# Three edits in a fused decoder kernel: an opening with split bias rows, two experts' first layer as F32R products of parts, and a reordered rotary opening

## The chip, the cores and the metric

The kernel runs on the 8 NeuronCores of one Trainium2 chip, two dies of four cores. Each core has a matrix engine (TensorE, PE in the profile; its weight loads are PEld), a vector engine (VectorE, DVE), an activation engine (ScalarE, ACT), a general engine (GpSimd, POOL) and an engine that issues transfers (SyncE, SP). The batch of 32 sequences is split over the cores, 4 sequences to each; the cores do not talk to each other. The metric is the device time in microseconds (us) of the slowest core.

## The reference, cut to what matters

Two decoder layers on `x` (32 x 64 x 128) with a context of the same shape; 16 heads of 8. After every sublayer: residual and layer norm. All in float32.

```python
x = norm(x + linear_attention(x))                 # A: phi(q) (phi(k)^T v) / sums, phi = elu + 1
x = norm(x + cross_attention(x, context, causal)) # B
x = norm(x + experts(x))                          # C: 2 shared experts, 4 routed, best 2 by a softmax gate
x = norm(x + rotary_attention(x))                 # D: rope on q and k, causal
x = norm(x + cross_attention(context, key mask))  # E: with relative position bias
x = norm(x + last_expert(x))                      # F: one expert, gelu, times its softmax probability
# experts, for each e:  relu(x @ w1[e] + b1[e]) @ w2[e] + b2[e],   w1: 128 x 512, w2: 512 x 128
# rope:  y * cos + turned(y) * sin, the turned projection is computed with turned weights
```

## The kernel before, in words

A core holds its 256 tokens as two tiles of 128. All weights are loaded once into SBUF by transfers that SyncE issues in a fixed order at the start. Every engine runs a list of instructions in program order, written out by hand; semaphores tie the lists together. So an instruction can be late because its data are late or because the one ahead of it on its engine waits.

*Opening (sublayer A).* `lin_project` on TensorE first runs `START_FILL` products of zeros (`keep_busy`), then four groups: the bias of the keys as a product of a row of ones (L327), the bias of the values (L329), the keys (L334) and the values (L337). The bias rows lie in `row`, of which only partition 0 holds data; GpSimd clears all 900 columns (L1359), then SyncE loads partition 0 (L287). ScalarE makes `exp_k` and `relu_k`, VectorE `v_ones` and `phi_k`, then TensorE `lin_state` (L350).

*Feed-forward C.* The 6 experts are cut into 24 blocks of 128 hidden columns. A block has a first-layer product into one of three banks (`hidden_half` for one token tile, L593; `hidden` for both, 256 columns, L602), ScalarE's relu (L867) and a second-layer product for each tile (`output`, L618), three blocks behind. Blocks 8 to 19 (experts 2 to 4 of `w_ff`, routed ones) go through `hidden`. VectorE meanwhile works out the gate (`gate_step`) and adds up the sums (L1201 to L1211); TensorE waits for `s_gate` and `s_sum_C` where it uses a bank again. GpSimd adds the relative bias and the key mask of layer E (`add_key_mask`, L1354).

*Rotary opening (D).* For each token tile TensorE opens the banks with the rows of bias (`open_rotated`, L423), projects keys and queries, plain and turned (`project_rotated`, L400), VectorE multiplies with cos and sin (`rope_products`) and adds (`rope_sum`, L1078). ScalarE and GpSimd spread the keys over heads (`mask_keys`, L819, and `mask_turned_keys`, L1345). Then causal masks (`masks`, L380) and scores (`scores`, L441), then maximum, subtraction and exponential.

Of the kernel before, what the change touches and what calls it, by code (L numbers as in the profile page):

```python
# [39 lines left out]
START_FILL = 7  # L40
# [6 lines left out]
KEYS_ACT = 4  # L47
# [3 lines left out]
def _columns(widths):  # L51
# [23 lines left out]
    ("D_bq", D), ("D_bk", D), ("D_bq_turned", D), ("D_bk_turned", D)])  # L75

# [28 lines left out]
def build(nc, x, xT_in, ctxT_in, pack_a, pack_b, pack_c, rows, w_experts, b2_rows, rel_table, key_mask, out):  # L105
    with ExitStack() as ctx:
# [70 lines left out]
        base_e = sb("base_e", [P, T, NR])  # L177
        minus_mean, gate_centred, turned_y = sb("minus_mean", [P, P]), sb("gate_centred", [P, NR]), sb("turned_y", [P, P])
# [43 lines left out]
        s_sum_F = sem("s_sum_F")  # L222
        s_minus_mean, s_centred_mm, s_centred, s_turned_sum_mm, s_turned_sum = names(
# [44 lines left out]
        SHARED_SUM = NE + 2  # L268
        SUMS = SHARED_SUM + NE
# [44 lines left out]
        def _(pe):  # L314
# [6 lines left out]
            def lin_project():  # L321

                pe.wait_ge(s_nothing, 1)
                keep_busy(ps_s[1][1], START_FILL)
                pe.wait_ge(s_rows, 16)
                for t in range(T):
                    pe.matmul(ps_t[t][:, 0:D], ones, R("bkv_lin")[:, 0:D], start=True, stop=False)  # L327
                for t in range(T):
                    pe.matmul(ps_s[1][0][:, t * D:(t + 1) * D], ones, R("bkv_lin")[:, D:], start=t == 0, stop=False,  # L329
                              skip_group_check=True)  # L330
                pe.wait_ge(s_pa_first, 16)
                pe.wait_ge(s_xT_in, 16)
                for t in range(T):
                    pe.matmul(ps_t[t][:, 0:D], xT_0[:, tok(t)], A("wkv_lin")[:, 0:D], start=False, stop=True)\  # L334
                        .then_inc(s_lin_kv, 1)
                for t in range(T):
                    mm = pe.matmul(ps_s[1][0][:, t * D:(t + 1) * D], xT_0[:, tok(t)], A("wkv_lin")[:, D:], start=False,  # L337
                                   stop=True, skip_group_check=True)
# [403 lines left out]
        def _(act):  # L742
# [72 lines left out]
            def mask_keys(t):  # L815

                act.wait_ge(s_rope_k, t + 1)
                for i in range(KEYS_ACT):
# [3 lines left out]
                last.then_inc(s_kh_act, 1)  # L822
# [119 lines left out]
            take_xT(2, 0)  # L942
            take_xT(2, 1)
            for t in range(T):
                mask_keys(t)
# [15 lines left out]
        def _(dve):  # L961
            def lin_features():
                dve.wait_ge(s_lin_kv, T + 1)
# [3 lines left out]
                for t in range(T):  # L967
                    dve.wait_ge(s_lin_exp, t + 1)
                    dve.scalar_tensor_tensor(phi_k[:, t, :], exp_k[:, t, :], 1.0, relu_k[:, t, :], ALU.min, ALU.add)\
                        .then_inc(s_phi_k, 1)  # L970
# [227 lines left out]

            def shared_bias():
# [54 lines left out]

            dve.memset(eps[:], EPS).then_inc(s_eps, 1)
# [44 lines left out]
        def _(pool):  # L1300
# [58 lines left out]
            pool.memset(row[:], 0.0).then_inc(s_row_zero, 1)  # L1359
# [134 lines left out]
```

## Time and profile before

| | |
|---|---|
| time before | 90.83 us, median of two runs (90.44 and 91.23) |
| the profiled execution's own time | 89.48 us |
| its span, slowest core (core 3) | 87.4 us; the eight cores 86.3 (core 2) to 87.4 |
| granted TensorE clock | 0.988 on cores 1 and 3, 1.000 on the others |
| busy: TensorE, its loads, VectorE, ScalarE, GpSimd | 77.1, 58.8, 54.5, 50.0, 24.0 us |

The profile is of one execution on the slowest core. A duration is that of an instruction from its start to its end in the engine's pipeline; for TensorE, whose records overlap, the pace is the distance from one start to the next. An F32 product stands in the trace as two loads and two records. What an engine waited for stands behind its row in square brackets.

### The profile page before, as it was taken

The numbers are of one execution on the slowest core, as the hardware profiler recorded it, in microseconds if no ns is written. First come the engines' busy times: TensorE is split into PE (matmuls) and PEld (weight loads), VectorE is DVE, ScalarE is ACT, GpSimd is POOL, SyncE is SP. The second block draws the span as 40 slices with busy tenths as digits, with TensorE's granted clock in tenths as the row PEclk, the third lists the DMA queues.
The fourth block names the chain that finished last, engine by engine and source line by source line (L and its number), as shares of the span: only waits on it lengthen the run. The fifth ranks groups of instructions, "written<-read, shape, count | busy, mean of one in ns | idle before, by whom it ended". The sixth has DMA issues, their size and how long they took to land.

```text
span 87.4 us, 1896 instructions; the slowest of 8 cores (86.3 to 87.4 us)
## 1 busy us (share of the span) xinstructions
PE 77.1 (88%) x697; PEld 58.8 (67%) x697; DVE 54.5 (62%) x163; ACT 50.0 (57%) x132; POOL 24.0 (27%) x33
## 2 busy tenths in 40 slices
PE   5998996979969999999999889979998899989910
PEld 2496462327759999999999777327793337979900
DVE  0203899798852129489014387699774898755770
ACT  4107056659537648755554616868947288837670
POOL 7501138200001299000000024889000000108820
PEclk9999999999999999999999999999999999999995
DMA  0789899999998200000000000000000000000002
GB/s 12 149 185 224 191 272 301 308 315 319 268 172 207 75 0 0 4 0 0 0 8 0 0 0 0 0 0 8 0 0 0 0 0 8 0 0 0 0 0 60
DMA packets 3193, 6.74 MB, mean 77 GB/s; under 512 B 369, under 2 KB 1777, under 8 KB 3186
## 3 DMA queue, kind: packets, MB, share of 16 engines
q1 hardware_dynamic: 2898, 6.44, 29.3%
q10 hardware_dynamic: 288, 0.20, 0.7%
q8 instruction: 5, 0.08, 0.4%
q14 instruction: 2, 0.02, 0.1%
HBM read 6.50 MB, written 0.13 MB: 76 GB/s over the span
## 4 chain that ended last, share of the span: by engine, by line
PE 62%; DVE 22%; ACT 6%; POOL 3%; issue 3%; ACTq 0%; POOLq 0%; DVEq 0%
PE ps_s L441 7%; PE ps_s L618 7%; PE ps_s L602 6%; PE ps_s L593 6%; DVE row_max L1083 6%; PE ps_s L318 4%; PE ps_m L618 4%; PE ps_m L482 4%; DVE shifted L1097 2%; PE ps_t L455 2%; ACT probs L827 2%; PE ps_m L493 2%; PE ps_t L618 2%; POOL g_exp L1320 2%; DVE x_new L1038 2%
## 5 line engine op out<-in xcount | busy, mean ns | idle before, releaser
L867 ACT ACTIVATE shifted<-ps_s,pc 128x128 f32<-128x128 f32 (+1 forms) x44 | 16.5, 395 | 9.6 <-PE ps_s L593 4.9
L1303 POOL TENSOR_TENSOR rstd<-var_eps,minus_half 128x1 f32<-128x1 f32 x7 | 4.1, 584 | 48.2 <-DVE var_eps L1031 48.2
L593 PE MATMUL ps_s<-xT,w_ff 128*128 128x128 f32 x64 | 11.3, 279 | 0.0
L593 PEld LDWEIGHTS ps_s<-xT,w_ff 128*128 128x128 f32 x64 | 9.1, 192 | 0.2 <-ACT shifted L867 0.2
L618 PE MATMUL ps_s<-w_ff,shifted 128*128 128x128 f32 x48 | 8.7, 282 | 0.0
L1083 DVE TENSOR_REDUCE row_max<-ps_s 128x16 f32<-128x1024 f32 x6 | 7.3, 1224 | 1.9 <-PE ps_s L441 1.7
L1097 DVE TENSOR_TENSOR shifted<-ps_s,row_max 128x512 f32<-128x512 f32 x12 | 7.7, 686 | 0.2
L618 PEld LDWEIGHTS ps_s<-w_ff,shifted 128*128 128x128 f32 x48 | 7.2, 191 | 0.3
L602 PE MATMUL ps_s<-xT,w_ff 128*128 128x256 f32 x24 | 7.2, 380 | 0.0
L827 ACT ACTIVATE probs<-shifted 128x512 f32<-128x512 f32 x9 | 5.5, 630 | 2.6 <-DVE shifted L1097 2.5
L455 PEld LDWEIGHTS ps_t<-pa,probs 128*128 128x128 f32 x36 | 3.8, 140 | 4.3 <-ACT probs L827 4.2
L455 PE MATMUL ps_t<-pa,probs 128*128 128x128 f32 x36 | 5.7, 286 | 1.0 <-ACT probs L827 0.6
L441 PE MATMUL ps_s<-k_heads_B,qT 64*64 64x512 f32 x32 | 4.8, 610 | 0.8 <-DVE k_heads_B L1045 0.5
L618 PE MATMUL ps_t<-w_ff,shifted 128*128 128x128 f32 x32 | 5.2, 289 | 0.3 <-ACT shifted L867 0.3
L1354 POOL TENSOR_TENSOR rel_keys<-rel,key_neg 128x1024 f32<-128x1024 f32 x2 | 4.7, 2377 | 1.7 <-DMA rel<-in_rel_table 1.7
L618 PEld LDWEIGHTS ps_m<-w_ff,shifted 128*128 128x128 f32 x32 | 4.8, 191 | 0.4
L618 PE MATMUL ps_m<-w_ff,shifted 128*128 128x128 f32 x32 | 4.9, 274 | 0.0
L318 PE MATMUL ps_s<-nothing 128*128 128x512 bf16 x10 | 4.0, 557 | 0.9 <-POOL nothing L1358 0.9
L618 PEld LDWEIGHTS ps_t<-w_ff,shifted 128*128 128x128 f32 x32 | 4.3, 190 | 0.7 <-ACT shifted L867 0.6
L846 ACT COPY probsT<-ps_t 128x512 f32<-128x512 f32 x6 | 3.5, 586 | 0.5 <-PE ps_t L455 0.2
L1336 POOL TENSOR_TENSOR k_heads_B<-kT_E,pa 128x2048 f32<-128x2048 f32 x1 | 3.6, 3632 | 0.4 <-DVE qkT L1078 0.4
L1038 DVE TENSOR_SCALAR x_new<-ps_m,mean_var,rstd 128x128 f32<-128x128 f32 x6 | 2.4, 408 | 2.1 <-ACT rstd L794 1.3
(199 smaller groups left out, 162.1 us busy)
## 6 DMA issues: line engine op xcount, KB each, us to landing
w_ff<-in_w_experts SPq DMA_DIRECT2D x7, 512.0 KB, 11.5
pc<-in_pack_c SPq DMA_DIRECT2D x1, 606.0 KB, 9.5
rel<-in_rel_table SPq DMA_DIRECT2D x2, 256.0 KB, 17.4
b<-in_b_rows SPq DMA_DIRECT2D x1, 448.0 KB, 17.1
pb<-in_pack_b SPq DMA_DIRECT2D x1, 289.5 KB, 5.4
pa<-in_pack_a SPq DMA_DIRECT2D x1, 140.0 KB, 4.0
pb<-in_pack_b SPq DMA_DIRECT2D x1, 128.5 KB, 3.7
xT<-in_xT SPq DMA_DIRECT2D x1, 128.0 KB, 2.9
```

Source lines behind the costliest of these rows:

```text
L318: pe.matmul(bank_[:], nothing[:].broadcast_to([P, P]), nothing[:].broadcast_to([P, 512]), start=True, stop=True)
L441: mm = pe.matmul(ps_s[t][half][batch(b), :], q[rows_, batch(b)], k_heads[lay.name][rows_, t * BT + b, :, :], start=False, stop=True, skip_ ...
L455: mm = pe.transpose(ps_t[half][:, i * P:(i + 1) * P], probs[:, t, first:first + 2, :], ident)
L593: pe.matmul(h_bank[(mine - 1) % 3][:, tok(t)], w1(expert(f, j), j % FB), xT[:, 1 + 3 * f, tok(t)], start=True, stop=True).then_inc(s_mm1, 1)
L602: pe.matmul(h_bank[(step(0, j) - 1) % 3][:, 0:N], w1(e, j % FB), xT[:, 1, :], start=True, stop=True)\
L618: pe.matmul(acc_bank[group][t][:, t * D:(t + 1) * D], h[:, (f * C_BLOCKS + j) % RING, tok(t)], w2(e, j % FB), start=first and f == 0 and ( ...
L827: act.activation(probs[:, t, some, :], shifted[:, t, some, :], ACT.Exp, scale=HD**-0.5 if lay is not LAYER_E else 1.0).then_inc(s_exp, 1)
L867: act.activation(h[:, k % RING, some], bank_[:, some], ACT.Relu if f == 0 else ACT.Gelu, bias=W("C_b1" if f == 0 else "F_b1")[:, j:j + 1]) ...
L1038: dve.tensor_scalar(x_new[:, n, t, :], y, mean_var[:, t, 0:1], rstd[:, t, :], ALU.subtract, ALU.mult)\
L1083: dve.tensor_reduce(row_max[:, t, :], ps_s_tile[t][:].rearrange("p (h k) -> p h k", k=S), AX.X, ALU.max)\
L1097: dve.tensor_tensor(shifted[:, t, some, :], ps_s[t][half][:].rearrange("p (h k) -> p h k", k=S), row_max[:, t, some].unsqueeze(2).broadcas ...
L1354: pool.tensor_tensor(rel_keys[:, t, :, :], rel[:], key_neg[:, t, :].unsqueeze(1).broadcast_to([P, H, S]), ALU.add)\
```

## The change

Three edits, at three places of the program.

*Opening.* The bias rows come in two transfers: the first 384 columns (ones and the biases of keys and values), cleared by VectorE, and the other 516, cleared by GpSimd. There is one fill less. The product that brings the value bias moves behind the value projection, and VectorE makes `phi_k` before it copies the values. TensorE before (`row` holds the bias rows, `pa` the projection weights):

```order
L318 MATMUL ps_s<-nothing 128x512 x6
L327 MATMUL ps_t<-row 128x128 [waits s_rows]
L327 MATMUL ps_t<-row 128x128
L329 MATMUL ps_s<-row 128x128 x2
L334 MATMUL ps_t<-pa,xT 128x128 [waits s_xT_in,s_pa_first]
L334 MATMUL ps_t<-pa,xT 128x128
L337 MATMUL ps_s<-pa,xT 128x128 x2
L341 MATMUL ps_m<-xT,pa 128x256 [waits s_pa_q]
```

and in the change:

```order
L325 MATMUL ps_s<-nothing 128x512 x5
L334 MATMUL ps_t<-row 128x128 [waits s_rows_first]
L334 MATMUL ps_t<-row 128x128
L338 MATMUL ps_t<-pa,xT 128x128 [waits s_xT_in,s_pa_first]
L338 MATMUL ps_t<-pa,xT 128x128
L341 MATMUL ps_s<-pa,xT 128x128 x2
L344 MATMUL ps_s<-row 128x128 x2
L348 MATMUL ps_m<-xT,pa 128x256 [waits s_pa_q]
```

The keys' projection now comes directly behind its bias, the values' bias last.

*Feed-forward C.* For the experts 3 and 4 of `w_ff` (routed ones) VectorE splits the first-layer weights and the input into a rounded part of type F32R (`w_hi`, `x_hi`) and the rest (`w_lo`, `x_lo`), and `hidden` forms three products into the same bank. GpSimd's `add_key_mask` waits until the splits are done. VectorE around the splits in the change; before, `g_max` followed directly on `x_new`:

```order
L1056 TENSOR_SCALAR x_new<-ps_m,mean_var,rstd 128x128 [waits s_rstd_power]
L1218 CAST w_hi<-w_ff 128x512 [waits s_w_in3]
L1220 TENSOR_TENSOR w_lo<-w_ff,w_hi 128x512 [waits s_w_hi]
L1218 CAST w_hi<-w_ff 128x512 [waits s_w_in4]
L1220 TENSOR_TENSOR w_lo<-w_ff,w_hi 128x512 [waits s_w_hi]
L1225 CAST x_hi<-xT 128x128 [waits s_xT]
L1227 TENSOR_TENSOR x_lo<-xT,x_hi 128x128 [waits s_x_hi]
L1225 CAST x_hi<-xT 128x128 [waits s_xT]
L1227 TENSOR_TENSOR x_lo<-xT,x_hi 128x128 [waits s_x_hi]
L1166 TENSOR_REDUCE g_max<-ps_m 128x2 [waits s_gate_mm]
```

Eight operations stand between the norm and the gate, and the last two wait for the second tile's `xT`.

*Rotary opening.* On TensorE the masks of the first tile move up behind the first tile's projections, and both openings of the second tile come before its transpose. TensorE before, from the second tile's opening to the scores:

```order
L423 MATMUL ps_m<-row 128x128 [waits s_sum_C1,s_rows]
L423 MATMUL ps_m<-row 128x128
L375 MATMUL ps_t<-pa,x_new 128x128 [waits s_x]
L423 MATMUL ps_s<-row 128x128 [waits s_sum_C1,s_rows]
L423 MATMUL ps_s<-row 128x128
L400 MATMUL ps_m<-xT,pc 128x128 [waits s_xT]
L400 MATMUL ps_m<-xT,pc 128x128
L400 MATMUL ps_s<-xT,pc 128x128 [waits s_xT]
L400 MATMUL ps_s<-xT,pc 128x128
L380 MATMUL ps_s<-causal,id 128x512 x2
L441 MATMUL ps_s<-k_heads_D,qkT 64x512 [waits s_kh_pool,s_kh_act,s_rope_q]
```

and in the change:

```order
L387 MATMUL ps_s<-causal,id 128x512 x2
L430 MATMUL ps_m<-row 128x128 [waits s_sum_C1,s_rows]
L430 MATMUL ps_m<-row 128x128
L430 MATMUL ps_s<-row 128x128 [waits s_sum_C1,s_rows]
L430 MATMUL ps_s<-row 128x128
L382 MATMUL ps_t<-pa,x_new 128x128 [waits s_x]
L407 MATMUL ps_m<-xT,pc 128x128 [waits s_xT]
L407 MATMUL ps_m<-xT,pc 128x128
L407 MATMUL ps_s<-xT,pc 128x128 [waits s_xT]
L407 MATMUL ps_s<-xT,pc 128x128
L448 MATMUL ps_s<-k_heads_D,qkT 64x512 [waits s_kh_pool,s_kh_act,s_rope_q]
```

The masks (`causal`) no longer stand between projections and scores. ScalarE's list changes with it: three of the first tile's four key masks come before the second tile's `xT`. VectorE takes both rotary sums of the second tile ahead of the maximum, the query sum first; the one that stood behind the first maximum is gone from there.

```diff
-START_FILL = 7
+START_FILL = 6
-KEYS_ACT = 4
+KEYS_ACT, MASK_SPLIT = 4, 3
+FIRST_ROW = ROWS["bkv_lin"].stop
+        w_hi, w_lo = (sb(n, [P, 2, F], F32R) for n in ("w_hi", "w_lo"))
+        x_hi, x_lo = (sb(n, [P, N], F32R) for n in ("x_hi", "x_lo"))
+        SPLIT = (NS + 1, NS + 2)
@@ sync
-            sp.wait_ge(s_row_zero, 1)
-            sp.dma_start(row[0:1, :], rows).then_inc(s_rows, 16)
+            sp.wait_ge(s_row_first_zero, 1)
+            sp.dma_start(row[0:1, 0:FIRST_ROW], rows[:, 0:FIRST_ROW]).then_inc(s_rows_first, 16)
             sp.dma_start(pa[:, FIRST_A:SECOND_A], pack_a[:, FIRST_A:SECOND_A]).then_inc(s_pa_q, 16)
             sp.dma_start(pa[:, SECOND_A:], pack_a[:, SECOND_A:]).then_inc(s_pa, 16)
+            sp.wait_ge(s_row_zero, 1)
+            sp.dma_start(row[0:1, FIRST_ROW:], rows[:, FIRST_ROW:]).then_inc(s_rows, 16)
@@ tensor, hidden(j)
                 pe.wait_ge(s_h, step(0, j) - 3)
+                if e in SPLIT:
+                    n, block_ = SPLIT.index(e), slice(j % FB * P, (j % FB + 1) * P)
+                    to = h_bank[(step(0, j) - 1) % 3][:, 0:N]
+                    pe.wait_ge(s_w_lo, n + 1)
+                    pe.wait_ge(s_x_lo, T)
+                    pe.matmul(to, w_hi[:, n, block_], x_hi[:], start=True, stop=False)
+                    pe.matmul(to, w_lo[:, n, block_], x_hi[:], start=False, stop=False)
+                    pe.matmul(to, w_hi[:, n, block_], x_lo[:], start=False, stop=True).then_inc(s_mm1, 1)
+                    return
                 pe.matmul(h_bank[(step(0, j) - 1) % 3][:, 0:N], w1(e, j % FB), xT[:, 1, :], start=True, stop=True)\
                     .then_inc(s_mm1, 1)
@@ tensor, body
             project_rotated(0, 1)
+            masks(LAYER_D, 0)
             open_rotated(1, 0)
+            open_rotated(1, 1)
             turn_x(2, 1)
-            open_rotated(1, 1)
             project_rotated(1, 0)
             project_rotated(1, 1)
-            masks(LAYER_D, 0)
@@ scalar, body
             take_xT(2, 0)
+            mask_keys(0, range(0, MASK_SPLIT))
             take_xT(2, 1)
-            for t in range(T):
-                mask_keys(t)
+            mask_keys(0, range(MASK_SPLIT, KEYS_ACT))
+            mask_keys(1, range(0, KEYS_ACT))
@@ vector
+            def split_weight(e):
+                n = SPLIT.index(e)
+                dve.wait_ge(s_w_in[e], 16)
+                dve.tensor_copy(w_hi[:, n, :], w_ff[:, e, 0:F]).then_inc(s_w_hi, 1)
+                dve.wait_ge(s_w_hi, n + 1)
+                dve.tensor_tensor(w_lo[:, n, :], w_ff[:, e, 0:F], w_hi[:, n, :].bitcast(F32), ALU.subtract)\
+                    .then_inc(s_w_lo, 1)
...
+            dve.memset(row[:, 0:FIRST_ROW], 0.0).then_inc(s_row_first_zero, 1)
...
             attention_body(LAYER_B)
+            for e in SPLIT:
+                split_weight(e)
+            for t in range(T):
+                split_input(t)
...
             rope_products(1, 0)
+            rope_products(1, 1)
+            rope_sum(1, 1)
             rope_sum(1, 0)
-            rope_products(1, 1)
@@ vector, attention_body
-                    if lay is LAYER_D and t == 0:
-                        rope_sum(1, 1)
@@ gpsimd
                 pool.wait_ge(s_rel, 16 * BT)
+                pool.wait_ge(s_x_lo, T)
```

## Rows read from the trace of the kernel before

**Rows 1.** The page's chain of waits: each engine's share of the span.

```profile
PE 62%; DVE 22%; ACT 6%; POOL 3%; issue 3%; ACTq 0%; POOLq 0%; DVEq 0%
```

**Rows 2.** Timeline, opening: start us, us, engine, line, operation, tiles, count.

```profile
0.75 0.85 POOL L1359 MEMSET row<- 128x900 f32 x1
...
0.88 3.17 PE L318 MATMUL ps_s<-nothing 128*128 128x512 bf16 x7 [0.88 <-POOL nothing L1358]
...
1.63 0.30 SPq L287 DMA_DIRECT2D row<-in_rows  x1
...
3.85 0.93 PEld L327 LDWEIGHTS ps_t<-row 128*128 128x128 f32 x4 [0.71 <-DMA row<-in_rows]
...
5.72 1.06 PE L334 MATMUL ps_t<-pa,xT 128*128 128x128 f32 x4
...
6.57 0.72 PE L337 MATMUL ps_s<-pa,xT 128*128 128x128 f32 x4
...
7.13 0.60 PE L341 MATMUL ps_m<-xT,pa 128*128 128x256 f32 x2
7.33 0.42 DVE L964 COPY v_ones<-ps_s 128x256 f32<-128x256 f32 x1 [3.08 <-PE ps_s L337]
...
8.10 0.52 PE L350 MATMUL ps_s<-v_ones,phi_k 64*128 64x144 f32 x4 [0.37 <-DVE phi_k L969]
```

**Rows 3.** Timeline of core 2, TensorE, in the same place.

```profile
4.70 0.62 PE L329 MATMUL ps_s<-row 128*128 128x128 f32 x4
5.15 0.61 PE L334 MATMUL ps_t<-pa,xT 128*128 128x128 f32 x4
```

**Rows 4.** Timeline of TensorE in feed-forward C.

```profile
37.14 0.60 PE L602 MATMUL ps_s<-xT,w_ff 128*128 128x256 f32 x2
37.57 0.61 PE L618 MATMUL ps_m<-w_ff,shifted 128*128 128x128 f32 x4
38.02 0.60 PE L602 MATMUL ps_s<-xT,w_ff 128*128 128x256 f32 x2
```

**Rows 5.** Chain in order of time, at layer D's masks: start us, us, what.

```profile
54.42 0.43 PE ps_s L380 x2
```

**Rows 6.** Timelines of GpSimd and VectorE in feed-forward C [idle before, releaser].

```profile
30.33 4.72 POOL L1354 TENSOR_TENSOR rel_keys<-rel,key_neg 128x1024 f32<-128x1024 f32 x2 [1.73 <-DMA rel<-in_rel_table]
...
32.16 0.17 DVE L1150 TENSOR_REDUCE g_max<-ps_m 128x2 f32<-128x8 f32 x1 [3.12 <-PE ps_m L558]
...
36.46 0.49 DVE L1211 SCALAR_TENSOR_TENSOR y_C<-ps_s,y_C 128x128 f32<-128x128 f32 x2 [1.06 <-PE ps_s L618]
...
43.49 0.61 DVE L1211 SCALAR_TENSOR_TENSOR y_C<-ps_m,g_weights,y_C 128x128 f32<-128x128 f32 x2 [2.19 <-PE ps_m L618]
46.38 0.61 DVE L1211 SCALAR_TENSOR_TENSOR y_C<-ps_s,g_weights,y_C 128x128 f32<-128x128 f32 x2 [2.28 <-PE ps_s L618]
```

**Rows 7.** Line L1206: its instructions, duration min/median/max in ns.

```profile
L1206 DVE SCALAR_TENSOR_TENSOR y_C<-b_sum,x_new x2: 279/1306/2334, 32.9 to 35.1; 128x128 f32<-128x128 f32 x2
```

**Rows 8.** Groups by line and shape, VectorE: count, busy us, mean ns, idle before.

```profile
L1090 DVE COPY ps_s<-rel_keys 128x512 f32<-128x512 f32 x1 | 0.7, 689 | 0.0
```

**Rows 9.** Timeline of the rotary opening.

```profile
51.98 0.29 DVE L1078 TENSOR_TENSOR qkT<-rotating 128x128 f32<-128x128 f32 x1
...
52.95 0.27 ACT L798 COPY xT<-ps_t 128x128 f32<-128x128 f32 x1 [2.42 <-PE ps_t L375]
53.11 1.28 ACT L819 ACTIVATE k_heads_D<-qkT,pa 128x128 f32<-128x128 f32 x4
...
54.01 0.42 DVE L1071 TENSOR_TENSOR rotating<-ps_m,pc 128x256 f32<-128x256 f32 x1 [0.43 <-PE ps_m L400]
...
54.80 1.28 ACT L819 ACTIVATE k_heads_D<-qkT,pa 128x128 f32<-128x128 f32 x4 [0.41 <-DVE qkT L1078]
...
56.30 1.13 ACT L759 COPY v_heads_D<-ps_t 64x128 f32<-64x128 f32 x4 [0.23 <-PE ps_t L408]
...
58.09 1.17 ACT L827 ACTIVATE probs<-shifted 128x512 f32<-128x512 f32 x2 [0.65 <-DVE shifted L1097]
```

More of the change, by code:

```diff
@@ L222, in build @@
         s_sum_F = sem("s_sum_F")
+        s_w_hi, s_w_lo, s_x_hi, s_x_lo = names("w_hi", "w_lo", "x_hi", "x_lo")
         s_minus_mean, s_centred_mm, s_centred, s_turned_sum_mm, s_turned_sum = names(
@@ L324, in lin_project @@
                 keep_busy(ps_s[1][1], START_FILL)
-                pe.wait_ge(s_rows, 16)
+                pe.wait_ge(s_rows_first, 16)
                 for t in range(T):
                     pe.matmul(ps_t[t][:, 0:D], ones, R("bkv_lin")[:, 0:D], start=True, stop=False)
-                for t in range(T):
-                    pe.matmul(ps_s[1][0][:, t * D:(t + 1) * D], ones, R("bkv_lin")[:, D:], start=t == 0, stop=False,
-                              skip_group_check=True)
                 pe.wait_ge(s_pa_first, 16)
@@ L336, in lin_project @@
                 for t in range(T):
-                    mm = pe.matmul(ps_s[1][0][:, t * D:(t + 1) * D], xT_0[:, tok(t)], A("wkv_lin")[:, D:], start=False,
+                    pe.matmul(ps_s[1][0][:, t * D:(t + 1) * D], xT_0[:, tok(t)], A("wkv_lin")[:, D:], start=t == 0,
+                              stop=False, skip_group_check=True)
+                for t in range(T):
+                    mm = pe.matmul(ps_s[1][0][:, t * D:(t + 1) * D], ones, R("bkv_lin")[:, D:], start=False,
                                    stop=True, skip_group_check=True)
@@ L813, in take_q, with mask_keys @@
                     act.copy(qT[:, t, :], ps_m[t][:, 0:P]).then_inc(s_q, 1)
-            def mask_keys(t):
+            def mask_keys(t, some):
                 act.wait_ge(s_rope_k, t + 1)
-                for i in range(KEYS_ACT):
+                for i in some:
                     last = act.activation(k_heads["D"][:, t * BT:(t + 1) * BT, i, :],
@@ L821, in mask_keys @@
                                           scale=A("half_mask")[:, i:i + 1])
-                last.then_inc(s_kh_act, 1)
+                if i == KEYS_ACT - 1:
+                    last.then_inc(s_kh_act, 1)
             def exponentiate(lay, t, half):
@@ L942, in _ @@
             take_xT(2, 0)
+            mask_keys(0, range(0, MASK_SPLIT))
             take_xT(2, 1)
-            for t in range(T):
-                mask_keys(t)
+            mask_keys(0, range(MASK_SPLIT, KEYS_ACT))
+            mask_keys(1, range(0, KEYS_ACT))
             for t in range(T):
@@ L962, in lin_features @@
             def lin_features():
+                for t in range(T):
+                    dve.wait_ge(s_lin_exp, t + 1)
+                    dve.scalar_tensor_tensor(phi_k[:, t, :], exp_k[:, t, :], 1.0, relu_k[:, t, :], ALU.min, ALU.add)\
+                        .then_inc(s_phi_k, 1)
                 dve.wait_ge(s_lin_kv, T + 1)
@@ L966, in lin_features @@
                     .then_inc(s_v_lin, 1)
[L967 to L970, printed above, removed]
             def lin_queries():
@@ L1197, in router_weight, with split_input @@
                     .then_inc(s_gate, 1)
+            def split_weight(e):
[5 more added lines that the diff above has]
+                    .then_inc(s_w_lo, 1)
+            def split_input(t):
+                dve.wait_ge(s_xT, normed(1, t))
+                dve.tensor_copy(x_hi[:, tok(t)], xT[:, 1, tok(t)]).then_inc(s_x_hi, 1)
+                dve.wait_ge(s_x_hi, t + 1)
+                dve.tensor_tensor(x_lo[:, tok(t)], xT[:, 1, tok(t)], x_hi[:, tok(t)].bitcast(F32), ALU.subtract)\
+                    .then_inc(s_x_lo, 1)
             def shared_bias():
@@ L1286, in _ @@
             attention_body(LAYER_B)
+            for e in SPLIT:
+                split_weight(e)
+            for t in range(T):
+                split_input(t)
             for n in range(2):
@@ L1358, in _ @@
             pool.memset(nothing[:], 0.0).then_inc(s_nothing, 1)
-            pool.memset(row[:], 0.0).then_inc(s_row_zero, 1)
+            pool.memset(row[:, FIRST_ROW:], 0.0).then_inc(s_row_zero, 1)
             pool.memset(minus_half[:], -0.5).then_inc(s_minus_half, 1)
```

8 lines of the change are left out of this document (4 added, 4 removed).

## The prediction

> **What bounds the kernel now.** I read the chain of waits first. TensorE holds 62% of it, VectorE 22%, ScalarE 6% [rows 1]: a gain counts mostly where it is on TensorE, elsewhere where the handover between engines ends last. So I took the places that the change touches in order of time, on core 3, the slowest.
>
> *Opening.* TensorE runs seven fills from 0.88; the weight load of L327 starts at 3.85 [rows 2]. It waited for the `row` transfer, which SyncE issues at 1.63 because GpSimd clears all 900 columns from 0.75 to 1.60. Then four groups of four 128-column records follow without a gap: L334 at 5.72 and L337 at 6.57 are 0.85 apart, 0.21 for a record, the 1.2 GHz level; L337 takes 0.56 to the next line, so the step to 2.4 GHz falls inside it [rows 2]. VectorE copies `v_ones` from 7.33 to 7.75, does `phi_k` behind it, and TensorE goes on at 8.10 [rows 2]. On core 2 a group takes only 0.45 (4.70 to 5.15) [rows 3]: there the step came some 2 us earlier, which is most of why core 3 is the slowest.
>
> *Feed-forward C.* Records end where the next begin: L602 at 37.14, L618 at 37.57, L602 at 38.02 [rows 4]. A 256-column first-layer product costs 0.435, four L618 records 0.45, that is 0.11 for a load and a 128-column record. No wait of TensorE shows. VectorE idles 3.12 before `g_max` at 32.16, and 2.19 and 2.28 before two sums [rows 6].
>
> *Rotary opening.* ScalarE copies `xT` of the second tile at 52.95; its two sets of masks start at 53.11 and 54.80, the value copies at 56.30, the first exponential at 58.09 [rows 9].
>
> **The change, part by part.** The sum is made against the profiled execution, 89.48 us with a span of 87.4; it lies 1.35 below the median of the two runs shown, 90.83. I carry the difference over to the median.
>
> *1. Opening: -0.45.* VectorE now clears the first 384 columns as its first work, at about 0.80. GpSimd's pace (0.85 for 900) would give 0.36, so SyncE issues the short transfer at about 1.2 instead of 1.63. Six fills end 0.43 to 0.45 before seven (3.17 for seven [rows 2]). L334, the ones product, should start at 3.45 to 3.6, 0.25 to 0.4 earlier. The step to 2.4 GHz I leave where it was, near 6.85: the fourth group then runs nearly all at 1.2 GHz and ends near 6.9 instead of 7.13, only 0.2 earlier. The second half is the order: keys are projected before the value bias, so `phi_k` is done while the values are still on TensorE, and `v_ones` arrives last. Before, 0.35 passed from its end (7.75) to TensorE (8.10); now one handover, some 0.1: 0.25 more. From 8.10 to attention B each step waits for the one before it, so I carry the 0.45 through. Bounds: 0 (the step comes later by as much) and -0.7 (0.43 and 0.25 whole). The second `row` transfer is one issue more on SyncE, 0.30 [rows 2], ahead of all that is queued behind it, but that queue starts 0.4 earlier: nothing lands later.
>
> *2. Products of parts: TensorE -0.83.* Eight first-layer products of 256 columns (experts 3 and 4) become 24 products of 256 columns. No row shows the type F32R, so its price needs bounds. The low one: the mask product L380, of one part on either side, takes 0.43 for two of 512 columns [rows 5], 0.11 for 256. The high one: F32 itself, 0.435; it leaves two records of 0.217 for 256 columns [rows 4], each at half the masks' pace, so four streams. VectorE rounds the parts so that one stream does. I take 0.11, by the mask row, since a load and a record also fit into 0.11 in L618: 3 x 0.11 = 0.33 for a block against 0.435, eight times, 0.83. Bounds for a block: 0.33 and 1.30.
>
> One page of the Trainium skill speaks against this part (TensorE: Matmul & The Clock Gate, The mechanism in Part 3): in the runs behind it a weight load overlaps running matmuls only where the row groups differ. These products use all rows, and a block has three loads where F32 has two. The L618 records use all rows too, and at 0.11 for load and record together they do not bear the rule out here. What it would do is rival D.
>
> *3. Splits on VectorE: 0 on the path.* Two casts and two subtractions of 512 columns at about 0.69 (the 512-column copy [rows 8]) and four operations of 128 columns at about 0.28 (the undisturbed one of L1206 [rows 7]) are 3.9. They can start when `x_new` of the second tile is done, 3.12 before 32.16, at 29.04, and end near 33.0. Behind them `g_max` comes 0.9 later. The first split product replaces the L602 of 37.14: 4 us of cover. `add_key_mask` on GpSimd now waits for the splits: 30.33 to 35.05 [rows 6] becomes about 33.0 to 37.7. It holds VectorE up: of two equal L1206 operations the first, inside GpSimd's work, took 2.33, the second 0.28 [rows 7]. So L1206 would end near 38.1 and the shared sums (36.46 to 36.95 [rows 6]) near 38.6, 1.65 later. Cover: the 2.19 before the sum of 43.49, less the 0.73 that TensorE has gained by then (seven of eight blocks), 1.46; the 0.2 left over goes into the 2.28 before 46.38. TensorE's own wait for the shared sums stands behind the eighth block (37.14 and seven times 0.88, less what is gained: 42 at the earliest). Nothing is on the path, but most of the cover is used.
>
> *4. Rotary opening: -0.1.* TensorE loses the masks (0.43 [rows 5]) between projections and scores, and VectorE has no `rope_sum(1, 1)` between maximum and subtraction. But ScalarE pays: three masks (1.28 for four, 0.32 each) now stand before the copy of `xT`. They start when the key sum ends, 51.98 + 0.29 = 52.27 [rows 9]; the copy starts near 53.25, 0.3 later. VectorE then does both products and the query sum before the key sum, 0.42 and up to 0.29 more. So the second set of masks starts near 55.75 instead of 54.80. The value copies follow without the former gap (54.80 + 1.28 to 56.30): 55.75 + 1.28 + 1.13 gives 58.16, a little less as ScalarE's instructions overlap, against 58.09. ScalarE then ends last, and what TensorE and VectorE won waits for it; a little may be left for the second tile. Bounds: -0.7 (masks and sum whole) and +0.3.
>
> Sum: -0.45 - 0.83 - 0.1 = -1.38. Profiled execution 88.1; median 90.83 - 1.38 = 89.45.
>
> **Rivals.**
> *A, the forecast*, 66%: 89.4.
> *B, the clock takes the opening back*, 10%: with one fill less the step to 2.4 GHz comes later by as much. For it: the cores' steps lie 2 us apart [rows 2, 3]. Against: TensorE is busy from 0.88 either way. 90.83 - 0.93 = 89.9.
> *C, VectorE becomes the bound of feed-forward C*, 6%: if GpSimd's work and VectorE hold each other up by another 2 us, the 1.46 and 2.28 do not cover it, and up to the 0.83 is lost: 90.3.
> *D, each product costs 0.22*, 6%: two streams, or 0.11 of load that does not hide before 0.11 of stream. 3 x 0.22 - 0.435 = 0.225, eight times, +1.8; with the other terms 92.1. Against it the pace of L618 [rows 4]. The page's rule on loads is 2 of these 6%.
> *E, slower*, 5%: F32R streams as F32 does, 0.435 a product in TensorE's queue, eight times 0.87 more, +6.9; 97.2. It decides for the stage from 0.145 a product (0.435 / 3), for the whole from 0.168 (0.55 more over 24 products). For it: no row shows the type. Against it: the mask row [rows 5].
> *F, the rotary opening gives its 0.7 whole*, 7%: if ScalarE's masks and copies overlap more than the rows show. 88.85.
>
> **Numbers.** The likeliest is 89.4. Medians of runs that lie 0.8 apart (90.44 and 91.23) add about 0.4 to each case, and term 1 has 0.3 either way. 88.3 to 90.8 takes in A, B, C and F and leaves out D, E and tails. Two per cent, about what a measurement of this kernel can tell from no change, is 1.8 us: faster than 89.0 asks for F or the better end of A, 0.25; slower than 92.65 are E and part of D, 0.08; the rest is 0.67.
>
> **What would show it.** In the profile of the changed kernel: the ones product at 3.45 to 3.6 and the state products at 7.6; a start to start of 0.11 in L614, L615 and L616; `rel_keys` from about 33 and no wait of TensorE for `w_lo` or `x_lo`; in layer D scores that come earlier relative to the norm before them, and a first exponential that does not. The prediction is wrong if a split product takes over 0.145, if TensorE waits in feed-forward C, or if the exponentials of layer D move by more than 0.3 relative to that norm.

## The result, and the profile after

The changed kernel takes 88.3 us, median of 11 runs (87.93 to 90.71). Beside it the kernel before took 89.51, median of 10 (88.73 to 91.23); the ratio is 0.9875, 95% interval 0.9842 to 0.9908. The prediction had said 89.4 against 90.83, a ratio of 0.985 (89.45 unrounded). The absolute number came out 1.1 lower mainly because the two runs of before that it started from are among the slower ones: their 90.83 became 89.51 with eight more. So 88.3 is the very end of the stated range (88.3 to 90.8): how narrowly it held was decided by luck, by which two runs of before were at hand, and not by the steps of the sum. Measured by ratio, the forecast gain was 1.5% and the measured one is 1.25%. Ratios and mean spans leave out the executions that ran in the chip's slower state (three of twelve of the changed kernel, the profiled one counted in).

The page of the changed kernel (its slowest core, core 2): the span, the busy rows of TensorE and VectorE, and the engines' shares of the chain of waits:

```profile
span 86.0 us, 1926 instructions; the slowest of 8 cores (84.8 to 86.0 us)
...
PE 75.7 (88%) x702; PEld 58.7 (68%) x704; DVE 59.9 (70%) x172; ACT 49.9 (58%) x132; POOL 23.8 (28%) x33
...
PE 59%; DVE 20%; ACT 11%; issue 4%; POOL 4%; ACTq 0%; POOLq 0%
```

VectorE's busy time rises from 54.5 to 59.9, yet its share of the chain falls from 22% to 20% [rows 1], and no split stands among the pieces of the chain: the added work is not on it. Of the 5.4, the eight operations of the splits are 3.2 and one sum that GpSimd's addition now holds up 1.9 (`b_sum`, 2.29 where it was 0.39). ScalarE's share rises from 6% to 11%.

**Stretches.** One kind of instruction cuts the program into comparable pieces: VectorE's normalisation, whose rows write `x_new`. In the changed kernel, second token tile, before feed-forward C, after it, after layer D, and at the end (timeline, VectorE):

```profile
28.05 0.41 DVE L1056 TENSOR_SCALAR x_new<-ps_m,mean_var,rstd 128x128 f32<-128x128 f32 x1 [0.69 <-POOL rstd L1340]
...
50.98 0.34 DVE L1056 TENSOR_SCALAR x_new<-y_C,mean_var,rstd 128x128 f32<-128x128 f32 x1
...
66.20 0.41 DVE L1056 TENSOR_SCALAR x_new<-ps_m,mean_var,rstd 128x128 f32<-128x128 f32 x1 [0.66 <-ACT rstd L810]
...
83.71 0.35 DVE L1056 TENSOR_SCALAR x_new<-y_F,mean_var,rstd 128x128 f32<-128x128 f32 x1 [0.42 <-ACT rstd L810]
```

50.98 - 28.05 is stretch C (22.93), 66.20 - 50.98 stretch D (15.22), 83.71 - 66.20 stretch E-F (17.51). These differences agree within 0.03 on nearly all eight cores, while the start of the first normalisation (first tile, behind layer A) varies by over a microsecond with the moment at which a core's clock rises. From there to the start of stretch C it is 15.55 in every kernel. Medians over the eight cores, us:

| kernel | first normalisation | C | D | E-F |
|---|---|---|---|---|
| before | 12.41 | 23.56 | 15.32 | 17.51 |
| changed | 11.79 | 22.93 | 15.21 | 17.52 |
| e1_opening | 11.59 | 23.56 | 15.32 | 17.51 |
| e2_products | 12.38 | 22.95 | 15.32 | 17.88 |
| e3_rotary | 12.06 | 23.56 | 15.20 | 17.51 |
| e4_no_pool_wait | 12.23 | 24.01 | 15.21 | 17.52 |
| e5_halves | 11.72 | 25.47 | 15.21 | 17.52 |
| e6_two_products | 12.04 | 21.98 | 15.20 | 17.51 |
| e7_key_sum_first | 11.66 | 22.94 | 16.62 (three cores 15.45) | 17.51 |
| e8_three_experts | 11.87 | 22.63 | 15.21 | 17.51 |
| e9_three_timed | 11.86 | 22.64 | 15.20 | 17.51 |
| e10_dummy | 12.11 | 22.95 | 15.32 | 17.52 |

So the gain is 0.63 in C, 0.11 in D, and the opening. For the opening one profile each is too little. Over all profiled kernels, the first normalisation starts at 11.83 in the mean of 64 cores with the new opening and at 12.27 of 32 cores without: 0.44 earlier, standard error 0.10. Together 1.18. As a check, the mean span over all cores is 86.60 in 26 executions of the kernel before (those that ran beside the first four experiments) and 85.49 in 9 of the changed kernel, 1.11 less; these did not run side by side.

*Opening*, timeline of core 2, where the clock rises late:

```profile
0.88 0.38 DVE L1286 MEMSET row<- 128x384 f32 x1 [0.88 <-PEq L1521]
...
1.28 0.30 SPq L292 DMA_DIRECT2D row<-in_rows  x1
...
3.30 0.93 PEld L334 LDWEIGHTS ps_t<-row 128*128 128x128 f32 x4 [0.58 <-DMA row<-in_rows]
...
5.17 1.06 PE L341 MATMUL ps_s<-pa,xT 128*128 128x128 f32 x4
...
6.03 0.96 PE L344 MATMUL ps_s<-row 128*128 128x128 f32 x4
...
6.82 0.60 PE L348 MATMUL ps_m<-xT,pa 128*128 128x256 f32 x2
7.02 0.42 DVE L986 COPY v_ones<-ps_s 128x256 f32<-128x256 f32 x1 [0.83 <-PE ps_s L344]
...
7.50 0.52 PE L357 MATMUL ps_s<-v_ones,phi_k 64*128 64x144 f32 x4
```

Against [rows 2]: the issue 1.28 (1.63), the first load 3.30 (3.85), L348 at 6.82 (7.13), and now 0.06 from the end of `v_ones` (7.44) to TensorE instead of 0.35. From L341 to L344 is 0.86, from L344 to L348 0.79: the clock rises inside L344 (the trace records the granted clock of 1.00 from 6.74 on), about where core 3 had it before (6.80).

One core can't show that the shorter fill left the clock alone, but all of them can. The recorded rise lies between 3.5 and 6.9 on the 96 profiled cores, at 5.14 in the mean of the 64 with the new opening and at 5.18 of the 32 without, the standard error of the difference being 0.22. A straight line of the first normalisation against the moment of the rise, with a step between the two openings, puts the step at 0.42 (standard error 0.03): at an equal rise, the new opening is that much earlier.

*Feed-forward C*, TensorE's records and two of its loads, core 2:

```profile
36.47 0.36 PE L614 MATMUL ps_s<-x_hi,w_hi 128*128 128x256 f32 x1
36.67 0.28 PE L615 MATMUL ps_s<-x_hi,w_lo 128*128 128x256 f32 x1
36.79 0.28 PE L616 MATMUL ps_s<-x_lo,w_hi 128*128 128x256 f32 x1
36.91 0.61 PE L634 MATMUL ps_m<-w_ff,shifted 128*128 128x128 f32 x4
37.27 0.36 PE L614 MATMUL ps_s<-x_hi,w_hi 128*128 128x256 f32 x1
...
36.56 0.19 PEld L615 LDWEIGHTS ps_s<-x_hi,w_lo 128*128 128x128 f32 x1
36.68 0.19 PEld L616 LDWEIGHTS ps_s<-x_lo,w_hi 128*128 128x128 f32 x1
```

A block takes 0.80 (36.47 to 37.27) instead of 0.88 [rows 4], and L615, L616 and L634 follow each other at 0.12. L614's record begins 0.20 ahead of L615's, while the four L634 records still run; less their 0.45 [rows 4], three products take 0.35. VectorE and GpSimd in the same place:

```profile
28.37 0.42 DVE L1218 CAST w_hi<-w_ff 128x512 fp32r<-128x512 f32 x1
...
31.21 0.29 DVE L1227 TENSOR_TENSOR x_lo<-xT,x_hi 128x128 fp32r<-128x128 f32 x1
...
31.64 4.72 POOL L1392 TENSOR_TENSOR rel_keys<-rel,key_neg 128x1024 f32<-128x1024 f32 x2 [3.63 <-issue]
31.86 2.29 DVE L1232 TENSOR_TENSOR b_sum<-b 128x128 f32<-128x128 f32 x1
...
36.64 0.48 DVE L1242 SCALAR_TENSOR_TENSOR y_C<-ps_s,y_C 128x128 f32<-128x128 f32 x2
...
42.36 0.61 DVE L1242 SCALAR_TENSOR_TENSOR y_C<-ps_m,g_weights,y_C 128x128 f32<-128x128 f32 x2 [0.90 <-PE ps_m L634]
45.16 0.61 DVE L1242 SCALAR_TENSOR_TENSOR y_C<-ps_s,g_weights,y_C 128x128 f32<-128x128 f32 x2 [2.20 <-PE ps_s L634]
```

The waits of 2.19 and 2.28 [rows 6] have become 0.90 and 2.20. VectorE still waits for TensorE, not TensorE for it: the one wait of TensorE in this stretch is 0.3 for ScalarE, as before.

*Rotary opening*, ScalarE and the sums it waits for:

```profile
51.10 0.99 ACT L835 ACTIVATE k_heads_D<-qkT,pa 128x128 f32<-128x128 f32 x3 [1.77 <-DVE qkT L1096]
...
53.98 0.49 DVE L1096 TENSOR_TENSOR qkT<-rotating 128x128 f32<-128x128 f32 x2
54.51 1.28 ACT L835 ACTIVATE k_heads_D<-qkT,pa 128x128 f32<-128x128 f32 x4 [1.94 <-DVE qkT L1096]
...
55.69 1.11 ACT L775 COPY v_heads_D<-ps_t 64x128 f32<-64x128 f32 x4
...
56.83 1.15 ACT L844 ACTIVATE probs<-shifted 128x512 f32<-128x512 f32 x2
```

The first exponential starts 5.85 after the norm (50.98); before it was 5.90 (58.09 [rows 9] less 52.19). The wait of 0.65 for VectorE [rows 9] is gone: ScalarE runs from the masks to the exponential without a gap and ends last.

### The profile page after: what moved, and what is told of

Its sections match the earlier page's. It is cut to its first block, busy times and chain, and to the rows that moved or that the text cites. A ratio compares the mean times of both kernels' runs of the same rounds, so it can differ in the third digit from the quotient of the medians.

```text
span 86.0 us, 1926 instructions; the slowest of 8 cores (84.8 to 86.0 us)
## 1 busy us (share of the span) xinstructions
PE 75.7 (88%) x702; PEld 58.7 (68%) x704; DVE 59.9 (70%) x172; ACT 49.9 (58%) x132; POOL 23.8 (28%) x33
## 4 chain that ended last, share of the span: by engine, by line
PE 59%; DVE 20%; ACT 11%; issue 4%; POOL 4%; ACTq 0%; POOLq 0%
PE ps_s L634 7%; PE ps_s L600 6%; PE ps_m L489 5%; PE ps_s L448 4%; PE ps_m L634 4%; PE ps_s L325 4%; DVE row_max L1101 3%; ACT k_heads_D L835 3%; PE ps_t L462 2%; ACT probs L844 2%; PE ps_m L500 2%; PE ps_s L618 2%; PE ps_t L634 2%; POOL g_exp L1357 2%; DVE shifted L1115 2%
## 5 line engine op out<-in xcount | busy, mean ns | idle before, releaser
L884 ACT ACTIVATE shifted<-ps_s,pc 128x128 f32<-128x128 f32 (+1 forms) x44 | 16.6, 396 | 8.9 <-PE ps_s L600 4.8
L634 PE MATMUL ps_s<-w_ff,shifted 128*128 128x128 f32 x48 | 8.7, 281 | 0.0
L634 PEld LDWEIGHTS ps_s<-w_ff,shifted 128*128 128x128 f32 x48 | 7.1, 191 | 0.2
L634 PE MATMUL ps_t<-w_ff,shifted 128*128 128x128 f32 x32 | 5.2, 289 | 0.3 <-ACT shifted L884 0.3
L634 PE MATMUL ps_m<-w_ff,shifted 128*128 128x128 f32 x32 | 4.8, 274 | 0.0
L835 ACT ACTIVATE k_heads_D<-qkT,pa 128x128 f32<-128x128 f32 x8 | 2.7, 394 | 3.7 <-DVE qkT L1096 3.7
L634 PEld LDWEIGHTS ps_t<-w_ff,shifted 128*128 128x128 f32 x32 | 4.3, 190 | 0.7 <-ACT shifted L884 0.6
L634 PEld LDWEIGHTS ps_m<-w_ff,shifted 128*128 128x128 f32 x32 | 4.3, 190 | 0.1
L1041 DVE BATCH_NORM_STATS2 stats<-ps_m 128x6 f32<-128x128 f32 x6 | 1.8, 299 | 3.0 <-PE ps_m L500 2.8
```

The source lines that it names most:

```text
L634: pe.matmul(acc_bank[group][t][:, t * D:(t + 1) * D], h[:, (f * C_BLOCKS + j) % RING, tok(t)], w2(e, j % FB), start=first and f == 0 and ( ...
L835: last = act.activation(k_heads["D"][:, t * BT:(t + 1) * BT, i, :], qkT[:, t, 1, :].rearrange("p (b s) -> p b s", b=BT), ACT.Copy, scale=A ...
L884: act.activation(h[:, k % RING, some], bank_[:, some], ACT.Relu if f == 0 else ACT.Gelu, bias=W("C_b1" if f == 0 else "F_b1")[:, j:j + 1]) ...
```

## The experiments

My theory was the prediction's sum, now by stretches; the rivals are in each expectation. The first four take the change apart.

**e1_opening**: the kernel before with the new opening alone.

```diff
-START_FILL = 7
+START_FILL = 6
...
+            sp.dma_start(row[0:1, 0:FIRST_ROW], rows[:, 0:FIRST_ROW]).then_inc(s_rows_first, 16)
...
+            dve.memset(row[:, 0:FIRST_ROW], 0.0).then_inc(s_row_first_zero, 1)
```

> The kernel before with the opening alone (short row transfer, one fill less, new order). Theory (the parts add up, each by what its stage shows): on a core with a late step to 2.4 GHz the state products start near 7.5 instead of 8.1, everything behind is 0.5 to 0.6 earlier, time 0.55 us lower, ratio 0.993 to 0.995. Rival (the clock gives it back: the step comes later by as much): state products of the slowest core at 7.9 or later, time lower by 0.2 at most, ratio 0.998 to 1.0.

Measured: 88.95 against 89.57, ratio 0.9928 (0.989 to 0.9967); the mean span of its cores is 86.20 against 86.60. That is the theory's case: the rival's 0.998 lies outside the interval. All stretches after the opening are those of before, so the 0.40 lies in the opening and none of it is given back later.

**e2_products**: the kernel before with the products of parts, their splits and GpSimd's wait alone.

```diff
+                    pe.matmul(to, w_hi[:, n, block_], x_hi[:], start=True, stop=False)
+                    pe.matmul(to, w_lo[:, n, block_], x_hi[:], start=False, stop=False)
+                    pe.matmul(to, w_hi[:, n, block_], x_lo[:], start=False, stop=True).then_inc(s_mm1, 1)
...
+                pool.wait_ge(s_x_lo, T)
```

> The kernel before with the products of parts alone (splits on VectorE, GpSimd's wait included). Theory: eight blocks of 0.80 instead of 0.88, 0.62 us lower from the first split product to the next norm, ratio 0.992 to 0.994. Rival (VectorE's lateness takes some back): less than 0.3 lower at the norm behind feed-forward C, ratio 0.997 or more.

Measured: 89.99 against 89.57, ratio 0.9988 (0.994 to 1.0036). By that number the rival won. The table says otherwise: stretch C falls to 22.95 as in the changed kernel, but E-F, which this edit does not touch, is 0.37 longer, on all eight cores. It is lost in one place, ahead of VectorE's last sum (core 0, whose products for that sum begin at 81.22 and take 1.11):

```profile
82.81 0.35 DVE L1274 SCALAR_TENSOR_TENSOR y_F<-ps_t,g_probs,x_new 128x128 f32<-128x128 f32 x1 [0.42 <-DVE g_probs L1209]
```

In the changed kernel the same two rows stand 0.05 apart (82.11 to 82.16). One thing that differs is that the whole change has one more instruction ahead on VectorE (the clearing of `row`). That became e10. Also, core 2 alone lost 0.97 more at 28 us (below).

**e3_rotary**: the kernel before with the rotary order alone.

```diff
+            masks(LAYER_D, 0)
             open_rotated(1, 0)
+            open_rotated(1, 1)
             turn_x(2, 1)
...
+            mask_keys(0, range(0, MASK_SPLIT))
             take_xT(2, 1)
...
+            rope_products(1, 1)
+            rope_sum(1, 1)
             rope_sum(1, 0)
-            rope_products(1, 1)
```

> The kernel before with the rotary opening reordered alone. Theory (ScalarE ends last and keeps what TensorE and VectorE won): counted from the second tile's norm, the first exponential moves by less than 0.1, the second tile's by 0.2 earlier, the heads' transpose by less than 0.1; ratio 0.998 to 1.001. Rival (masks and sum leave the path whole): 0.4 to 0.7 earlier, ratio 0.992 to 0.996.

Measured: 89.12 against 89.57, ratio 0.9939 (0.9905 to 0.9973): the rival's number. By the stretches it is 0.12: the first exponential comes at 5.85 instead of 5.90, the second tile's at 8.23 instead of 8.47, and D ends 0.12 earlier on every core; nothing else moves. The mean span of all cores fell by 0.27 (86.60 to 86.33), the slowest core by more. Some 0.15 of the mean span (its standard error is 0.06) and 0.4 of the time stay unexplained. This edit touches nothing ahead of the first normalisation, where the cores of one kernel differ by over 1 us; chance there could do it, but no run shows that.

**e4_no_pool_wait**: the changed kernel without GpSimd's wait for the splits.

```diff
-                pool.wait_ge(s_x_lo, T)
```

> The changed kernel without GpSimd's wait for the splits, so that its additions of the key mask run from about 30.2 as before, at the same time as the splits. Theory (a VectorE operation with two SBUF inputs stands still while GpSimd's addition runs): the two subtractions of the input end 3 to 4 us later, near 35; g_max and with it ScalarE's exponential of the gate come late, TensorE waits in feed-forward C for about 1 to 2 us; ratio to the kernel before 0.998 to 1.01. Rival (the splits have cover enough): no wait of TensorE, ratio 0.986 to 0.990 as the changed kernel.

Measured: 89.28, ratio 0.9972 (0.9943 to 1.0002). C takes 24.01 on every core, 1.08 more than with the wait and 0.45 more than before the change. The size is the theory's, the path is not. Timeline of core 7:

```profile
29.08 4.67 POOL L1391 TENSOR_TENSOR rel_keys<-rel,key_neg 128x1024 f32<-128x1024 f32 x2 [2.42 <-DMA rel<-in_rel_table]
29.15 2.38 DVE L1225 CAST x_hi<-xT 128x128 fp32r<-128x128 f32 x1
...
31.56 2.34 DVE L1227 TENSOR_TENSOR x_lo<-xT,x_hi 128x128 fp32r<-128x128 f32 x1
...
34.08 0.29 DVE L1227 TENSOR_TENSOR x_lo<-xT,x_hi 128x128 fp32r<-128x128 f32 x1
...
34.68 0.21 ACT L929 ACTIVATE g_exp<-g_shifted 128x8 f32<-128x8 f32 x1 [1.74 <-DVE g_shifted L1167]
34.79 1.72 ACT L884 ACTIVATE shifted<-ps_s,pc 128x256 f32<-128x256 f32 x4
35.30 0.70 PE L618 MATMUL ps_s<-xT,w_ff 128*128 128x256 f32 x2 [0.80 <-ACT shifted L884]
...
36.20 0.36 PE L614 MATMUL ps_s<-x_hi,w_hi 128*128 128x256 f32 x1
```

The two operations of the first tile's input that run beside GpSimd's two additions take 2.38 and 2.34 instead of 0.22 and 0.29. But `x_lo` is done at 34.37, 1.8 before the first split product. What is late is the gate, queued behind the splits on VectorE: ScalarE waits 1.74 for its shift, the ReLUs (L884) stand behind that exponential on ScalarE, and TensorE waits 0.80 at L618, an F32 product, for a hidden bank that the ReLU has not emptied. A wait for x_lo on TensorE never appears.

**e5_halves** prices a product of parts by its load.

```diff
-                    pe.matmul(to, w_hi[:, n, block_], x_hi[:], start=True, stop=False)
...
+                    for t in range(T):
+                        pe.matmul(to[:, tok(t)], w_hi[:, n, block_], x_hi[:, tok(t)], start=True, stop=False)
...
```

> The changed kernel, but each of the three products of parts is given as two products of 128 columns, so that a block of the two split experts loads six weights instead of three for the same columns. All times from the start of the second tile's normalisation before feed-forward C to that of the second tile's after it (23.56 us in the kernel before, 22.93 in the changed one, the same on every core within 0.03). Theory: a product of parts costs what its weight load and record cost, 0.117 to 0.12 us start to start, whatever its columns; six then take 0.70 to 0.72 instead of 0.36, so a block takes 1.15 instead of 0.80 and the stretch 22.93 + 8 x 0.35 = 25.7. Rival 1: the columns set the pace (256 columns at 2.4 GHz are 0.107): the stretch stays 22.9 to 23.2. Rival 2: with 128 columns a product of parts falls to the F32 pace and more, 0.2 or above each: 26.5 or more.

Measured: C 25.47, eight blocks longer by 2.54, so 0.32 a block for three more products, 0.106 each. TensorE, core 0:

```profile
36.43 0.28 PE L615 MATMUL ps_s<-x_hi,w_hi 128*128 128x128 f32 x1
36.54 0.28 PE L616 MATMUL ps_s<-x_hi,w_lo 128*128 128x128 f32 x1
...
36.76 0.66 PE L636 MATMUL ps_m<-w_ff,shifted 128*128 128x128 f32 x4
```

A record of 128 columns takes 0.11 from start to start, one of 256 takes 0.12. So the price goes by the number of products, a load and a record each; twice the columns add 0.01. Both rivals fall.

**e6_two_products** removes the third product, and with it leaves the low part of the input out of the sum.

```diff
-                    pe.matmul(to, w_lo[:, n, block_], x_hi[:], start=False, stop=False)
-                    pe.matmul(to, w_hi[:, n, block_], x_lo[:], start=False, stop=True).then_inc(s_mm1, 1)
+                    pe.matmul(to, w_lo[:, n, block_], x_hi[:], start=False, stop=True).then_inc(s_mm1, 1)
```

> The changed kernel without the third product (high part of the weights by low part of the input), which leaves the low part of the input out of the sum. Theory: TensorE sets the pace of these eight blocks, and each product costs it 0.117 to 0.12 us, so a block falls from 0.80 to 0.68 and the stretch through feed-forward C from 22.93 us to 22.0 (8 x 0.12 = 0.96 less). Rival: something else is next at 0.80 a block (the ReLU of ScalarE takes 0.48 and waits 0.33 for TensorE in each block; VectorE's sums are late): then the stretch stays above 22.5.

Measured: C 21.98, 0.95 less, 0.119 for each of the eight products removed. TensorE sets the pace of these blocks even at two products.

**e7_key_sum_first** goes for the 1.94 that ScalarE waits for the key sum.

```diff
             rope_products(1, 0)
+            rope_sum(1, 0)
             rope_products(1, 1)
             rope_sum(1, 1)
-            rope_sum(1, 0)
```

> The changed kernel, but VectorE forms the second tile's rotary keys before it turns to that tile's queries (products, sum, products, sum). Counted from the start of the second tile's normalisation after feed-forward C, the first exponential of layer D starts at 5.85 us in the changed kernel and at 5.90 before; the second tile's exponential at 8.23 and 8.47. Theory: ScalarE is last at the first exponential: its four masks of the second tile wait 1.94 us for the key sum, and the copies of the values and the exponential stand behind them. The keys come 0.65 earlier, and the exponential starts where VectorE's first subtraction ends: 5.85 - 0.28 = 5.57. Rival: GpSimd's masks of the same tile then run beside VectorE's query products and sum and stretch the sum (as that sum of the first tile takes 0.69 inside GpSimd's masks instead of 0.29): row maximum and subtraction come 0.4 later, and the exponential starts at 5.85 or later.

Measured: the rival's case, and worse. The first exponential comes at 6.07, D takes 15.45 on three cores and some 16.65 on five. Timeline of core 0, then its granted clock in windows (busy of TensorE, PEclk), then the same window of core 3:

```profile
52.73 1.05 POOL L1382 TENSOR_TENSOR k_heads_D<-qkT,pa 128x512 f32<-128x512 f32 x1 [1.67 <-DVE qkT L1096]
53.02 0.90 DVE L1096 TENSOR_TENSOR qkT<-rotating 128x128 f32<-128x128 f32 x1
...
55.88 1.17 ACT L844 ACTIVATE probs<-shifted 128x512 f32<-128x512 f32 x2 [0.90 <-DVE shifted L1115]
...
56.56 0.66 PE L462 MATMUL ps_t<-pa,probs 128*128 128x128 f32 x4 [1.06 <-ACT probs L844]
```

```profile
56.00:58.00 2.00, 1.30 (x12) 1.00 0.04 8
58.00:60.00 2.00, 2.00 (x36) 0.69 0.00 0
60.00:62.00 2.00, 2.00 (x11) 0.50 0.00 0
```

```profile
58.00:60.00 2.00, 1.86 (x39) 1.00 0.03 8
```

The query sum, now inside GpSimd's masks, takes 0.90 instead of 0.29, and VectorE, not ScalarE, is last: ScalarE now waits 0.90 for the subtraction. With the keys early the second tile's scores come early too, so TensorE idles 1.06 before the exponentials' transposes, where the changed kernel idles 0.43. Behind that, core 0's clock falls to the 1.2 GHz level (0.50) for some 3 us, as on the four other cores with the long stretch, and that costs 1.2; core 3 idles as long and keeps 2.4 GHz (1.00). Why one core falls and another does not, no row here shows.

**e8_three_experts** splits the first routed expert too.

```diff
-        SPLIT = (NS + 1, NS + 2)
+        SPLIT = (NS, NS + 1, NS + 2)
```

> The changed kernel with a third routed expert (the first one) split into parts as well: four more blocks of three products, two more passes of VectorE over 512 columns (0.42 and 0.69 us). Theory: four blocks give 0.08 us each, so the stretch through feed-forward C falls from 22.93 to 22.6, as the splits end 1.1 us later (3.6 + 1.1 = 4.7 us after the stretch begins, ahead of the first of these blocks at some 6) and the gate's shift, which ScalarE's exponential waits for, still has about 2.2 us of room on that engine, of which 1.1 go. Rival: the later splits push the gate's shift, the sum of the biases and the start of the sums on VectorE behind, as without GpSimd's wait (24.01): the stretch stays at 22.9 or rises.

Measured: C 22.63, 0.30 less, 0.075 a block. The gate's shift came 0.9 later, and ScalarE's exponential not at all. It beats both kernels, so it was timed:

> The kernel with three experts split again, now timed against the kernel before. From its stretches: 55.35 us from the start of the second tile's normalisation before feed-forward C to that of the last one, against 56.39 before (1.04 less) and 55.66 in the changed kernel, and an opening that is 0.45 earlier in the mean of the cores: 1.49 of 89.5 us, a ratio of 0.983 (0.980 to 0.987). Rival: the opening of the slowest core takes part of it back, since the time is that of the core whose clock rises last: 0.987 to 0.990, no better than the changed kernel's 0.9875.

**e9_three_timed**, the same kernel: 87.84 against 89.29, ratio 0.9832 (0.9791 to 0.9873), mean span 85.13 against 86.61, 1.48 less where 1.49 was forecast. The rival falls. Of the 1.48, 0.3 are new against the change studied; the intervals of the two ratios (0.9875 and 0.9832) overlap, so the stretches show this step, the ratios alone do not.

**e10_dummy**: e2 with one small memset ahead of VectorE's first instruction.

```diff
+            dve.memset(minus_mean_dummy[:], 0.0)
             dve.memset(eps[:], EPS).then_inc(s_eps, 1)
```

> The kernel before with the products of parts alone, which lost 0.37 us in its last stretch on all eight cores (17.88 us from the second tile's normalisation after layer D to the last one, 17.51 in the kernel before), ahead of VectorE's last sum. One small memset of a tile that nothing reads is put ahead of VectorE's first instruction. Theory: the stall belongs to a place in VectorE's program, and one more instruction ahead of it moves it to where the engine waits anyway: 17.51. Rival: it belongs to the work there (TensorE delivers later): 17.88 again.

Measured: E-F is 17.52 on every core, so an added instruction saves 0.36. Core 2:

```profile
82.87 0.21 DVE L1210 TENSOR_SCALAR g_probs<-g_exp,g_inv 128x1 f32<-128x1 f32 x1
83.14 0.35 DVE L1275 SCALAR_TENSOR_TENSOR y_F<-ps_t,g_probs,x_new 128x128 f32<-128x128 f32 x1
```

The loss in e2 was no price of the products. It belonged to a place in VectorE's program. (The memset also brings a new small tile, which could move other tiles in SBUF; the changed kernel has no such tile and 17.52 as well.) One thing stands beside that place in the traces: a transfer of the kind "instruction" on queue q14 starts 0.63 to 0.68 behind this sum on all eight cores of e2, 0.28 to 0.59 ahead of it in e10, and only after the span's end in the kernel before. Whether the loading of instructions is the cause was not tried.

## Why the prediction held, and where its steps were off

- **The whole.** Rival A happened; B to F did not. The sum said -1.38, the stretches give -1.18, the mean span -1.11. None of the three signs of being wrong that it named appeared: a split product takes 0.12, TensorE's waits in feed-forward C are those of before, and the two exponentials of layer D move by 0.05 and 0.24. One thing was luck: the products alone cost 0.37 in E-F (e2), which the forecast had no term for, and the whole change escapes it by the memset that its opening adds (as e10 suggests).
- **Term 1, opening, -0.45.** Measured -0.44 (standard error 0.10). The ones product starts at 3.42, a little ahead of the 3.45 to 3.6 named, and the state products at 7.50 against 7.6 on a late core. Rival B falls: with one fill less the clock did not rise later by 0.43 (5.14 against 5.18 in the mean), and at an equal rise 0.42 is gained. The forecast left open how much the time follows the slowest core's clock, and that may be where the single parts' ratios scatter.
- **Term 2, products, -0.83: mis-sized.** Measured -0.63. The step that was off is the price of 0.11, taken from the masks and from L618: it is 0.12 (e6: 0.119), so a block saves 0.08 and not 0.105. Rivals D and E fall with e5 and e6. The Trainium skill's rule (TensorE: Matmul & The Clock Gate, The mechanism in Part 3), by which a load overlaps a running product only where the row groups differ, is not borne out here (the same section also lets a load go ahead into a background weight buffer; no row here shows where a load goes): L616's load starts at 36.68, 0.01 after L615's record began, in the same rows, and the price is 0.12 with the load's 0.19 in it.
- **Term 3, splits, 0 on the path.** Right in its result, too cautious in its sizes: a cast of 512 columns takes 0.42, not 0.69; the splits end 3.0 after the second tile's `x_new` (28.46 to 31.50), not 3.9; and the shared sums end at 37.12, which is 37.70 on the clock of before, where 38.6 was forecast. It overlooked that GpSimd's moved addition also holds up `b_sum` (2.29 instead of 0.39). Even so, of the wait that the forecast had used up (1.65 of lateness against a cover of 1.46) 0.90 was left. That left room for a third expert, which the forecast had not seen. What made GpSimd's wait matter (e4) is not in the prediction: not TensorE's cover for the splits but the gate behind them.
- **Term 4, rotary, -0.1.** Measured -0.11, by the mechanism named: ScalarE is last, its second masks start at 54.51, which is 55.72 on the clock of before against 55.75 forecast. Half of it comes at the first exponential, the rest with the second tile.

## What to carry to other kernels

Where TensorE bounds a stage of F32 products of 256 columns, replacing one by three F32R products of parts (the product of the two low parts is left out) gains about 0.08 us, if another engine has room for the splits; count that room to the next instruction queued behind the splits, not only to the product that needs them. Where another engine stands behind a piece of VectorE's work, keep GpSimd's large operations away from it by a wait: without the wait 1.08 us were lost here, and with it the same kind of hold-up (`b_sum`) cost nothing, since nothing near waited for it. And price a part by stretches between two instructions that occur on every core before trusting a ratio: here the ratios of three parts lay up to 0.5% from their stretches, while the stretches agreed within 0.03 us.

## What was not expected of the hardware

- A place in VectorE's program costs 0.37 us on all eight cores (e2), and one idle memset ahead removes it (e10).
- TensorE stands still for up to 0.97 us near 28 us on one core, with no wait that the profile names. In e2 it happens on core 2 (first row). There a transfer of the kind "instruction" stands in the window 26 to 27; on core 0, which loses nothing, in the window 21 to 22 (the two lower rows):

```profile
28.94 0.38 PE L597 MATMUL ps_s<-xT,w_ff 128*128 128x128 f32 x1 [0.70 <-issue]
```

```profile
q8 instruction: 1, 0.02, 8.6%
...
q8 instruction: 1, 0.02, 6.8%
```

  e3 (core 5) and e10 (core 2) lose 0.70 in the same stretch, each on one core. Counted from a core's own first normalisation, this transfer (the first one on q8 behind 15 us) starts 6.45 to 13.15 later on the 96 profiled cores. The seven cores on which it starts latest, from 12.42 on, lose 0.15 to 0.97 in stretch C, and no other core loses more than 0.05. So the late transfer goes with the loss; that it causes it was not tried, as no run moved the transfer alone.
- Beside GpSimd's additions (two in 4.67 us) not only VectorE's subtraction of two inputs takes 2.34 instead of 0.29, but a cast of one input takes 2.38 instead of 0.22 (e4).
